# Moving three one-hot lookups of each unit one subtile ahead, with two first lookups in plain f32

### Which function is being tuned?

```python
e = stack([tbl_0[ids[:, 0]], ..., tbl_25[ids[:, 25]]], axis=1)       # 2048 x 26 x 128
combined = concatenate([dense_features[:, None, :], e], axis=1)       # 2048 x 27 x 128
interactions = einsum('bnd,bmd->bnm', combined, combined)
flat = interactions[:, triu_i, triu_j]                                # 351 pairs a sample
h = concatenate([dense, flat, dense], axis=1)
h = maximum(h @ W_top1 + b_top1, 0)                                   # 512
h = maximum(h @ W_top2 + b_top2, 0)                                   # 256
y = h @ W_top3
```

### What was edited?

Each unit's first three lookups (N0 to N2) are done in the stretch of the preceding unit's first subtile. The layer pieces H4, H5 and W move forward in the even stretches, and H6 away from W. The first and the last stretches are reordered. The first unit looks up two tables in f32 straight from the loaded rows, with eight f32 matmuls each; these two tables are split after the other early ones, and the three late tables inside the main loop. Some loads change their places in the queue.

```diff
+DIRECT = 2
+SPLITS = [*range(DIRECT, EARLY), *range(DIRECT), *range(EARLY, NHOT)]
...
-EVEN = "t L5 g0 g1 L6 g2 g3 L7 g4 g5 L8 g6 g7 T0 D L9 T1 H4 H5 W T2 H6".split()
-ODD = "t L0 g0 g1 L1 g2 g3 L2 g4 g5 L3 g6 g7 T0 H0 T1 L4 H1 T2 H2 H3".split()
-
-FIRST = "S0 S1 S2 L0 T0 S3 L1 S4 L2 T1 S5 L3 S6 T2 L4 S7 T3 L5 S8 D L6 S9 T4".split()
-SECOND = "L0 g0 g1 L1 g2 g3 L2 g4 g5 L3 g6 g7 T0 T1 L4 T2".split()
-THIRD = "t x L5 g0 g1 L6 g2 g3 L7 g4 g5 L8 g6 g7 T0 D L9 T1 T2 M".split()
-LAST = "t g0 g1 T0 g2 g3 T1 g4 g5 T2 g6 g7".split()
-AFTER = "t H0 g0 g1 g2 g3 H1 g4 g5 g6 g7 H2 H3 H4 H5 W X0 X1 X2 X3 H6 X4 X5 X6".split()
+EVEN = "t L8 H4 H5 W g0 g1 L9 H6 g2 g3 g4 T0 g5 g6 g7 D N0 T1 N1 T2 N2".split()
+ODD = "t L3 g0 g1 L4 g2 g3 L5 g4 g5 L6 g6 g7 T0 H0 T1 L7 H1 T2 H2 H3".split()
+
+FIRST = "S0 S1 L0 T0 S2 L1 S3 L2 T1 S4 L3 L4 S5 T2 L5 S6 T3 D L6 T4".split()
+SECOND = "L0 L1 g0 g1 S7 g2 g3 L2 S8 g4 g5 L3 S9 g6 g7 L4 T0 L5 T1 L6 L7 T2".split()
+THIRD = "t x L8 g0 g1 L9 g2 g3 g4 T0 g5 g6 g7 D N0 T1 N1 T2 N2 M".split()
+LAST = "t g0 g1 g2 g3 T0 g4 g5 g6 g7 H0 T1 H1 H2 H3 T2 H4".split()
+AFTER = "t H5 W g0 g1 g2 g3 g4 g5 g6 g7 H6 X0 X1 X2 X3 X4 X5 X6".split()
...
             sp.dma_start(all_ids[:, 0:1, :], ids[:, 0:1, :]).then_inc(first_ids_loaded, 16)
-            load_table(sp, 0)
             sp.dma_start(hot_ids[:, 0:FIRST_IDS, :].rearrange("p t s -> p (t s)"),
                          ids_by_unit[0:1, 0:FIRST_IDS * UNIT].to_broadcast([P, FIRST_IDS * UNIT])
                          ).then_inc(first_hot_ids_loaded, 16)
+            load_table(sp, 0)
             load_table(sp, 2)
...
             load_dense(0)
+            load_hot_ids(1, 0)
             for t in range(EARLY, NHOT):
                 load_table(sp, t)
-            load_hot_ids(1, 0)
             load_dense(1)
...
                 if u > 0:
                     load_dense(u + 1)
+                if u + 2 < NU:
+                    load_hot_ids(u + 2, 1)
                 store(u)
                 load(u)
-                if u + 2 < NU:
-                    load_hot_ids(u + 2, 1)
...
                         pick = onehot[0:TP, (2 * m + c2) % OB, c, :]
+                        if u == 0 and t < DIRECT:
+                            last = nc.tensor.matmul(sums[:, n % SB, 0:UNIT], raw(t)[:, chunk * D:(chunk + 1) * D],
+                                                    pick.bitcast(F32), start=(chunk == 0), stop=(chunk == NCH - 1))
+                            continue
...
-                    if at == 0 or at == 1 and k >= EARLY:
-                        pe.wait_ge(hot_ready, k + 1)
+                    if at == 0 and k < DIRECT:
+                        pe.wait_ge(staged[k], 32)
+                    elif at == 0 or at == 1:
+                        pe.wait_ge(hot_ready, SPLITS.index(k) + 1)
...
-            for t in range(NHOT):
-                make_onehot(t)
-                split(t)
+            for m in range(NHOT):
+                if DIRECT <= m < DIRECT + EARLY:
+                    split(m - DIRECT)
+                make_onehot(m)
             for kind, at, k in work:
                 if kind == "L" and NHOT <= lookup_no["L", at, k] + 2 < len(lookups):
-                    make_onehot(lookup_no["L", at, k] + 2)
+                    m = lookup_no["L", at, k] + 2
+                    make_onehot(m)
+
+                    if m - NHOT - 1 in range(LATE):
+                        split(EARLY + m - NHOT - 1)
```

More of the change, by code:

```diff
@@ L85, in in_order @@
         of = {"t": ("T", j - 1), "x": ("T", j - 1), "M": ("M", 0), "g": ("G", j - 1), "T": ("T", j), "D": ("D", u), "S": ("S", 0),
-              "L": ("L", u + j % 2), "H": ("H", layers), "W": ("W", layers), "X": ("H", nu - 1)}
+              "L": ("L", u + j % 2), "N": ("L", u + 1), "H": ("H", layers), "W": ("W", layers), "X": ("H", nu - 1)}
         for x in step:
             kind, at = of[x[0]]
+            if x[0] == "N" and at == nu:
+                continue
             out.append((kind, at, NB - 1 if x == "t" else NB if x == "x" else int(x[1:] or 0)))
@@ L192, in raw @@
         def raw(t):
-            if t < EARLY - 1:
-                flat, at = feats[0:TP, 2:4, :, :].rearrange("p a s f -> p (a s f)"), t
-            elif t == EARLY - 1:
+            if t < EARLY and t != DIRECT - 1:
+                flat, at = feats[0:TP, 2:4, :, :].rearrange("p a s f -> p (a s f)"), t if t < DIRECT - 1 else t - 1
+            elif t == DIRECT - 1:
                 flat, at = h1[0:TP, :, :].rearrange("p c n -> p (c n)"), 0
@@ L507, in _, with split @@
             nc.vector.memset(ones[:, :], 1.0).then_inc(ones_ready, 1)
-            def split(t):
-                dve.wait_ge(hi_ready, t + 1)
+            def split(n):
+                t = SPLITS[n]
+                dve.wait_ge(hi_ready, n + 1)
                 high = hot_hi[0:TP, t, :, :].rearrange("p c d -> p (c d)").bitcast(F32) if t >= EARLY else high_copy
@@ L562, in split @@
                     nc.scalar.activation(high, raw(t), ACT.Copy).then_inc(high_part, 1)
-                    act.wait_ge(high_part, t + 1)
-                    if t > 0:
-                        act.wait_ge(hot_ready, t)
+                    act.wait_ge(high_part, n + 1)
+                    if n > 0:
+                        act.wait_ge(hot_ready, n)
                     else:
```

### What does the profiler show before the change?

The page is one execution under the profiler, slowest core; times in us unless marked ns, Lnnn a source line. Parts: engine busy times, 40 slices in busy tenths (PEclk is TensorE's granted clock), DMA queues, the critical chain, the costliest instruction groups (busy, mean ns, idle before and its releaser), DMA issues.

```text
span 374.8 us, 13340 instructions
## 1 busy us (share of the span) xinstructions
PE 334.8 (89%) x6058; PEld 305.7 (82%) x6058; DVE 207.4 (55%) x197; ACT 183.9 (49%) x258; POOL 257.8 (69%) x281
## 2 busy tenths in 40 slices
PE   0577698989998999989998999989999899978897
PEld 0576598887898899979997999979898899966796
DVE  1896798862683755837386563845575563500000
ACT  4589336544537254544536354463545455465132
POOL 6777777777777777777777777777777777730330
PEclk9999699999999999999999999999999999998999
DMA  7999455356216542346225362256225342153310
GB/s 201 252 249 267 150 176 187 116 154 194 88 53 205 148 129 68 132 139 209 58 68 197 88 200 68 78 189 187 86 69 194 89 129 69 56 188 98 91 21 3
DMA packets 30792, 50.05 MB, mean 134 GB/s; under 512 B 18388, under 2 KB 20464, under 8 KB 30737
## 3 DMA queue, kind: packets, MB, share of 16 engines
q1 hardware_dynamic: 21372, 30.16, 25.8%
q0 software_dynamic: 8768, 17.37, 16.8%
q10 hardware_dynamic: 596, 1.68, 1.5%
HBM read 38.68 MB, written 10.49 MB: 131 GB/s over the span
## 4 chain that ended last, share of the span: by engine, by line
PE 78%; DMA 9%; DVE 5%; SPq 3%; issue 2%; ACT 2%; DVEq 0%
PE sums L372 19%; PE sums L374 17%; PE quads L391 13%; PE sums L411 10%; DMA hot_ids<-ids_by_unit 7%; PE sums L422 7%; PE turned L360 7%; PE sums L402 3%; DVE onehot L527 3%; SPq L261 2%; DMA gram_scratch<-gram 1%; PE sums L437 1%; ACT h L612 1%; DVE weighed L538 1%; DMA z<-gram_scratch 1%
## 5 line engine op out<-in xcount | busy, mean ns | idle before, releaser
L324 POOL DMA_INDIRECT rows<-table,all_ids x262 | 250.0, 954 | 80.6 <-issue 78.9
L527 DVE TENSOR_TENSOR onehot<-hot_ids,numbers 125x1024 fp32r<-125x1024 int32 x154 | 180.9, 1217 | 104.3 <-PE sums L374 70.8
L372 PE MATMUL sums<-onehot,hot_hi 125*128 125x256 f32 x616 | 160.9, 299 | 21.4 <-DVE hot_lo L512 17.1
L374 PE MATMUL sums<-onehot,hot_lo 125*128 125x256 f32 x616 | 152.8, 285 | 0.0
L372 PEld LDWEIGHTS sums<-onehot,hot_hi 125*128 125x128 f32 x616 | 118.8, 193 | 24.5 <-issue 18.0
L374 PEld LDWEIGHTS sums<-onehot,hot_lo 125*128 125x128 f32 x616 | 119.1, 193 | 0.0
L595 ACT ACTIVATE feats<-sums 128x256 f32<-128x256 f32 x77 | 53.5, 695 | 97.1 <-PE sums L374 93.1
L578 ACT ACTIVATE feats<-turned 128x512 f32<-128x512 f32 (+1 forms) x66 | 78.9, 1213 | 16.1 <-PE turned L360 15.8
L391 PE MATMUL quads<-feats 128*27 128x27 f32 x4096 | 56.2, 194 | 5.2 <-issue 2.9
L391 PEld LDWEIGHTS quads<-feats 128*27 128x27 f32 x4096 | 45.6, 106 | 18.0 <-issue 6.7
L411 PE MATMUL sums<-z,w 117*128 117x256 f32 (+1 forms) x192 | 44.3, 366 | 0.5 <-DMA z<-gram_scratch 0.5
(11 more groups left out here) (45 smaller groups left out, 89.0 us busy)
## 6 DMA issues: line engine op xcount, KB each, us to landing
hot_ids<-ids_by_unit SPq DMA_DIRECT2D x15, 640.0 KB
gram_scratch<-gram SPq DMA_DIRECT2D x7, 864.0 KB
rows<-table,all_ids POOLq DMA_INDIRECT x262, 7.4
gram_scratch<-gram SPq DMA_DIRECT2D x7, 416.0 KB
z<-gram_scratch SPq DMA_DIRECT2D x84, 29.2 KB
feats<-table SPq DMA_DIRECT2D x4, 448.0 KB
w<-table SPq DMA_DIRECT2D x3, 448.0 KB
dense_t<-dense_by_dim SPq DMA_DIRECT2D x8, 128.0 KB, 2.5
```

The lines of the kernel that those rows point to most:

```text
L324: nc.gpsimd.indirect_dma_start(out=rows[:, j % 2, f, :], out_offset=None, in_=tables[t], in_offset=bass.IndirectOffsetOnAxis(ap=all_ids[:, ...
L372: nc.tensor.matmul(sums[:, n % SB, 0:UNIT], hot_hi[0:TP, t, chunk, :], pick, start=(chunk == 0), stop=False)
L374: last = nc.tensor.matmul(sums[:, n % SB, 0:UNIT], hot_lo[0:TP, t, chunk, :], pick, start=False, stop=(chunk == NCH - 1))
L527: nc.vector.tensor_tensor(onehot[0:TP, (2 * m + c2) % OB, :, :], hot_ids[0:TP, t, :].unsqueeze(1).to_broadcast([TP, HC, UNIT]), numbers[0: ...
```

### How long did it take before?

| | us |
|---|---|
| time, median of 3 (lowest, highest) | 375.48 (374.92, 376.6) |
| profiled execution: its own time | 376.66 |
| profiled execution: its span in the trace | 374.8 |
| TensorE busy: matmuls | 334.8 (89%) |
| TensorE busy: weight loads, beside the matmuls | 305.7 (82%) |
| GpSimd busy | 257.8 (69%) |
| VectorE busy | 207.4 (55%) |
| ScalarE busy | 183.9 (49%) |

### Faster or slower?

Slower: a run takes 0.61% more time than it did.

| | before | after |
|---|---|---|
| time, median over 20 runs each (lowest to highest), us | 377.47 (374.61 to 379.52) | 380.41 (375.98 to 384.41) |
| ratio, 95% interval | | 1.0061 [1.0037, 1.0086] |
| profiled execution: time / span, us | 376.66 / 374.8 | 380.77 / 379.0 |
| TensorE busy with matmuls, us | 334.8 | 342.3 |
| mean granted TensorE clock | 0.986 | 0.964 |

TensorE is busy 7.5 us longer for the same number of matmul records (6058), since more of them ran at the lower clock and two lookups run in f32.

What follows compares the result with a forecast made beforehand. TensorE was taken to bound the kernel between about 60 and 334 us, so only its idle time counted. From 375.5 us, 5 (head), 6 (middle) and 0.5 (end) came off: 364 us, range 359 to 370.

Steps and rivals of the forecast that it cites:

- the head: Kernel start, paced by VectorE: its 5.49 us wait gone, fifteen lookups fed by about 58 us, not twelve; 5 us won.
- the middle: Output product's 6.8 us wait for VectorE's weighed sum over six units, now covered by a lookup and two product pieces; 6 us won.
- the end: Last store and load less covered: new wait of about 3 us, against 3 to 4 us of small idle gone; 0.5 us won.
- The f32 lookups: First unit's two f32 lookups: 3.5 us each against about 2 for a second-layer piece, falling where TensorE waits.
- The gathers: Kernel end: gather pace unchanged, last issued at 331.21 us; TensorE can come about 10 us earlier before they hold it.
- The way to slower: f32 lookups at low clock, about 7 us each, late splits delay weights, gathers and z loads stall every unit; about 379 us.

### Why was the prediction wrong?

The main cause: the change moves the first layer of the last unit but one, H0, 9.4 us earlier in TensorE's order (from 344.24 to 334.82 us), and the data that it needs come only 1.3 us earlier. TensorE stands 6.1 us before H0, with the last subtile's transposes and products behind it. Two separate edits show it. With the layers of that unit put behind the last products, and nothing else, the kernel took 373.84 us, ratio 0.992 to the kernel before; with the order left as it is and the twelve loads of the data spread over three queues, which cut the wait to 0.74 us, it took 375.47, ratio 0.993. The changed kernel stands at 1.006. The wait is why the change lost, but not all that the forecast had wrong: without it the gain is 0.7 to 0.8%, where 3% was forecast (364 against 375.5 us). Of the forecast 5 us at the head, 6 in the middle and 0.5 at the end, the profiles show 0.9 lost, 8.9 won and 12.2 lost, together 4.2 us lost, the difference of the two spans (379.0 - 374.8).

Point by point:

- The end, forecast as a new wait of about 3 us that the small idle times pay for: this step failed, by its cause as much as by its size. The forecast looked for the wait at the last store and load, and took H0 as work that could be moved forward freely. But H0's data were already just in time before: stored at 327.17 us, loads issued from 331.93 on one queue for 9.79 us, H0 at 344.24. The forecast reckons with none of these times. In the profiles the same work from the last stretch's start to the end took 52.4 us after, 40.2 before: 12.2 us more. TensorE's idle time there grew by 6.7 us (7.0 to 13.8), of which 6.1 are the wait. Its busy time grew by 5.5 us (33.2 to 38.7), at a mean granted clock of 0.80 instead of 0.96; the forecast has no term for this. About 2.2 us of it are H0 itself at half clock (334.82 to 344.90 us, less the wait, is 3.95 us, while a piece at full clock takes 1.73); about 2.8 are the four first-layer pieces of the last unit (361.20 to 367.60 us, 6.40 us, while they took 3.57 in the run with the layers behind the products). The lower clock did not come from the wait: with the loads spread over three queues and 0.74 us of wait, TensorE was still busy 38.1 us. That it comes from the new order of this stretch, with stops of 0.9 to 1.4 us in front of three pieces ahead of H0, is likely but was not isolated.
- The head, forecast as 5 us won: not there. With the old head put back, but for three lookups that stay moved ahead, the ratio was 1.0063, the same as with the new one. Three lookups more were done by the fourth stretch, worth 6.0 us at 2.0 us each, and that stretch began 6.9 us later (82.38 against 75.49 us; 79.54 and 81.74 in two other runs with this head). The wait of 5.49 us for ids did go. But the forecast had VectorE through fifteen one-hots by 58 us; it was about 60.7 (58.38 us plus a third of the 6.87). The first table to be split now lands third, at 15.31 us, so the third one-hot ends later than before, and a table at 33 us stops VectorE for another 1.84 us. After that the weights, whose loads wait for the last split, start 8.4 us later (58.49 us against 50.05) and stand in the queue ahead of the next ids, for which VectorE waits 4.6 us. How much each of these cost TensorE was not isolated.
- The f32 lookups, forecast at 3.5 us each, to fall where TensorE waits anyway: they took 6.7 us and 3.6 us, so the first was undersized. The overlap held: behind them TensorE still waited 7.0 us in six places for one-hots, and with the old head in their place the kernel was no faster.
- The middle, forecast as 6 us: held, and was mildly undersized. From the fourth stretch's first transposes to the last stretch's, the kernel before took 259.1 us (75.49 to 334.59), the one after 244.2 (82.38 to 326.56). Three lookups fewer, 2.0 us each, explain 6.0 of the 14.9 us; 8.9 us remain, of which 6.8 are the wait for the weighed sum, which no longer appears. Two other runs with the same order there took 243.0 and 245.5 us. In all, TensorE reached the last stretch 8.0 us earlier (12.1 and 7.3 in those two runs), where 11 were forecast: near, but in part by luck, since the middle made up for the head.
- The gathers, forecast to let TensorE come about 10 us earlier and no more: held. With the layers behind the products the last transposes ran at 334.50 us instead of 343.80, and their weight load waited 0.95 us for gathered rows.
- The way to slower that was given 0.04, about 379 us, came near the measured 380.41 by luck. The slow first f32 lookup and the late weights did come, but at no cost that the run with the old head shows; the stalls in every unit did not. TensorE has one wait for the products from DRAM, and none over 0.2 us that the profile puts down to gathered rows.

The Trainium skill, on the page "DMA: Bandwidth & Descriptors", section "Issuing engines are not separate DMA queues", says that issuing DMAs on several engines saves only the issuing time, "which is usually small relative to the DMA itself". Here the first half agrees: with the loads on three queues, SyncE's issuing fell from 9.8 to 3.3 us, and H0 went on 6.4 us after the first load was issued instead of 11.4. The second half does not: twelve loads of 29.2 KB took 9.8 us to issue on one queue, 0.82 us each, and on the chain of the changed kernel only 2.29 us lie between the last issue and H0.

### What carries over to other kernels?

Before moving a piece of work ahead in an engine's order, look up when its data arrive, not only whether the engine has time: a piece that never waited may have been just in time, and then, as here, it holds back everything behind it in that order. Where data come back through DRAM, count the store, the issue of every load on its queue, and the landing; the issue alone can be the largest part (here 9.8 of the 16.3 us from store to use), and can be spread over other queues. A lead won in the middle of a kernel is worth only what the end can take: see what would bind next (here the round trip of the products, then the gathers) and size the gain by that.

### What did the runs show of the hardware?

The lower clock cost nearly as much as the wait (5.5 us more busy time for the same work, against 6.1), and did not hang on it. In the kernel after, the granted clock was 1.00 from 320 to 326 us, 0.50 from 332 to 335, before the wait, after a stretch in which TensorE was busy 3.9 of 6 us, 0.50 again right after the wait, and 0.51 from 360 to 367 us, behind 2.05 us without work: 1.2 instead of 2.4 GHz for pieces on the chain. With the wait cut from 6.13 to 0.74 us, TensorE's busy time in the last stretch fell only from 38.7 to 38.1 us, against 33.2 in the kernel before. The table of states in Part 1 of the Trainium skill's page "TensorE: Matmul & The Clock Gate" gives two levels, idle at 1.2 GHz and busy at 2.4; the stretches that lie wholly at one level here (0.50 and 1.00) agree.

An f32 lookup of eight matmuls took 3.62 us at full clock (16.23 us) against 2.0 us for its sixteen in the split form (78.05 to 80.03 us). The first one took 6.74 us (9.21 us). Its stretch is listed with a granted clock of 1.00, so the half clock that its length suggests is not shown.

What the idle times of 1 to 2 us in front of product pieces are, for which the profile shows no releaser (6.7 us in seven places after, 2.9 us before), stays open; no run isolates them.
